# Attention factors read from PSUM: a second exponential on ACT in a four-layer graph network

**Profiler page.** How to read it: one execution, slowest core, us unless ns; L and a number is a source line. 1 busy time by engine, 2 the same in 40 slices (tenths; PEclk the granted TensorE clock), 3 DMA queues, 4 the chain that set the end, 5 groups by cost and what they waited for, 6 DMA issues and landing times. The chain is left out here.

```text
span 4302.8 us, 62945 instructions
## 1 busy us (share of the span) xinstructions
PE 2855.5 (66%) x19910; PEld 2542.4 (59%) x19911; DVE 2983.0 (69%) x7075; ACT 1294.5 (30%) x1568; POOL 2650.9 (62%) x2665
## 2 busy tenths in 40 slices
PE   3676667666746656666657466666666657997688
PEld 2566656665635555555556355565555547887566
DVE  4767776777666666666565577777777777996545
ACT  2323232323234444444441223222222313443100
POOL 3777777777537777777771477777777733554000
PEclk7566656665666676777679677777877768998799
DMA  2222222222234555545551233333333314541453
GB/s 73 61 62 62 60 61 60 60 58 58 49 77 118 140 143 138 137 129 140 144 145 55 79 105 105 104 105 104 104 104 105 104 54 98 116 114 46 117 181 88
DMA packets 163300, 415.61 MB, mean 97 GB/s; under 512 B 61299, under 2 KB 88271, under 8 KB 156840
## 3 DMA queue, kind: packets, MB, share of 16 engines
q0 software_dynamic: 95296, 224.30, 18.8%
q1 hardware_dynamic: 64404, 187.52, 16.5%
q10 hardware_dynamic: 3432, 1.61, 0.1%
HBM read 345.77 MB, written 67.48 MB: 96 GB/s over the span
## 5 line engine op out<-in xcount | busy, mean ns | idle before, releaser
L558 POOL DMA_INDIRECT e21G<-table,e21src x858 | 824.3, 961 | 391.0 <-issue 254.3
L558 POOL DMA_INDIRECT e0G<-table,e0src x858 | 821.4, 957 | 325.4 <-issue 251.2
L1533 POOL DMA_INDIRECT t1G<-table,t1idx x806 | 762.3, 946 | 324.9 <-issue 241.3
L1608 PE MATMUL t1psW<-t1CO,t1G 128*128 128x192 f32 x1612 | 443.8, 440 | 206.1 <-issue 181.0
L1608 PEld LDWEIGHTS t1psW<-t1CO,t1G 128*128 128x128 f32 x1612 | 379.2, 264 | 212.7 <-issue 182.9
L591 PE MATMUL e0psQ<-Q,e0OT 121*128 x1716 | 306.8, 317 | 39.5 <-issue 35.0
L591 PEld LDWEIGHTS e0psQ<-Q,e0OT 121*128 121x128 f32 x1716 | 304.7, 281 | 45.0 <-issue 45.0
L598 PE MATMUL e21psQ<-Q,e21OT 121*128 x1716 | 242.7, 289 | 98.5 <-DVE e21G L843 59.0
L1859 DVE TENSOR_TENSOR t1AT<-t1AT,t1psW 128x192 f32 x186 | 65.1, 350 | 342.7 <-PE t1psW L1608 342.5
L2287 POOL TENSOR_TENSOR e22Z<-e22Z,e22C 121x847 f32<-121x847 f32 (+1 forms) x104 | 200.2, 1956 | 166.3 <-ACT e22Z L2278 166.3
L598 PEld LDWEIGHTS e21psQ<-Q,e21OT 121*128 121x128 f32 x1716 | 208.7, 194 | 133.2 <-DVE e21G L843 88.1
(11 more groups left out here) (453 smaller groups left out, 5925.5 us busy)
## 6 DMA issues: line engine op xcount, KB each, us to landing
e22C<-counts SPq DMA_DIRECT2D x26, 1487.0 KB
llC<-planes SPq DMA_DIRECT2D x52, 743.5 KB
Q<-in_type_p SPq DMA_DIRECT2D x62, 416.0 KB
counts<-X SPq DMA_DIRECT2D x13, 1487.0 KB
planes<-SKIP SPq DMA_DIRECT2D x26, 743.5 KB
counts<-RES SPq DMA_DIRECT2D x13, 1487.0 KB
e0G<-table,e0src POOLq DMA_INDIRECT x858
e21G<-table,e21src POOLq DMA_INDIRECT x858
```

The costliest lines, as they stand in the source:

```text
L558: nc.gpsimd.indirect_dma_start(out=G[:, u, t, 0:width], out_offset=None, in_=table, in_offset=bass.IndirectOffsetOnAxis(ap=src[:, u, t:t + ...
L1533: nc.gpsimd.indirect_dma_start(out=G[:, q % 2, t, :], out_offset=None, in_=table, in_offset=bass.IndirectOffsetOnAxis(ap=idx[:, q * GT + t ...
L1608: mmi = nc.tensor.matmul(psW[:, k % 2, 0:WIN * NBAS], G[:, q % 2, t, :], CO[:, k % 2, i].rearrange("p b w -> p (b w)"), start=(i == 0), st ...
```

**Starting point.**

| | us |
|---|---|
| median of three runs | 4309.91 |
| the profiled execution's own time | 4304.6 |
| its span | 4302.8 |
| TensorE matmuls busy | 2855.5 |
| DVE busy | 2983.0 |
| ACT busy | 1294.5 |
| GpSimd busy | 2650.9 |
| first exponential of e0 to its last | 112.7 to 1188.2 |
| first exponential of e21 to its last | 2459.7 to 3503.8 |

**Computes.**

```python
alpha = jnp.einsum('ehc,ehc->eh', q[dst], k[src]) / np.sqrt(ch)
m = jax.ops.segment_max(alpha, dst, num_segments=n)
ea = jnp.exp(alpha - jax.lax.stop_gradient(m)[dst])
denom = jax.ops.segment_sum(ea, dst, num_segments=n)
attn = ea / (denom[dst] + EPS)
out = jax.ops.segment_sum(attn[:, :, None] * v[src], dst, num_segments=n)
```

**Change tried.** ACT writes the exponentials first into `factors`, a view of the first bank of psT with 33 x H elements a partition, then into G as before. DVE waits for the first and reads the factors there. TensorE waits for the second ahead of its sums.

```diff
+        factors = psT[:, 0, 0:T * H].rearrange("p (t h) -> p t h", h=H)
...
                     pe.wait_ge(S["sums_free"], s + 1)
+                    pe.wait_ge(S["weights_done"], s + 1)
...
                     act.wait_ge(S["diff_ready"], s + 1)
+                    nc.scalar.activation(factors.rearrange("p t h -> p h t"), A[:], ACT.Exp).then_inc(S["factors_made"], 1)
                     nc.scalar.activation(G[:, u, :, wo:wo + H].rearrange("p t h -> p h t"), A[:], ACT.Exp).then_inc(S["weights_done"], 1)
                     one_hot(s + 1)
...
-                    dve.wait_ge(S["weights_done"], s + 1)
+                    dve.wait_ge(S["factors_made"], s + 1)
                     for b, tiles in enumerate(BATCH):
                         t0, t1 = tiles[0], tiles[-1] + 1
                         v = G[:, u, t0:t1, vo:vo + D].rearrange("p t (h c) -> p t h c", h=H)
-                        V.tensor_tensor(v, v, bc(G[:, u, t0:t1, wo:wo + H].unsqueeze(3), [128, t1 - t0, H, C]), ALU.mult).then_inc(S["values_ready"], 1)
+                        V.tensor_tensor(v, v, bc(factors[:, t0:t1, :].unsqueeze(3), [128, t1 - t0, H, C]), ALU.mult).then_inc(S["values_ready"], 1)
```

More of the change, by code:

```diff
@@ L505, in attention_pass @@
         numbers = psT[:, 1, 512 - BN:512]
+        factors = psT[:, 0, 0:T * H].rearrange("p (t h) -> p t h", h=H)
         names = ("waited", "rows_wanted", "scores_made", "edges_in", "edges_used", "slots_free", "spread_ready", "spread_free", "targets_ready", "ends_ready",
-                 "ends_turned", "local_ready", "local_turned", "local_taken", "picked", "distance_taken", "carry_ready", "carry_turned", "diff_ready", "weights_done", "values_ready",
+                 "ends_turned", "local_ready", "local_turned", "local_taken", "picked", "distance_taken", "carry_ready", "carry_turned", "diff_ready", "factors_made", "weights_done", "values_ready",
                  "sums_done", "sums_free", "merge_ready", "merge_done", "pe_waited", "consts", "squared", "one_set", "act_waited", "exp_wanted", "exp_made", "root_wanted", "rooted", "row_ready")
```

**Outcome.** New time over old: 1.0029, so close to no change.

With the change the kernel took 4319.21 us in the median of 15 runs (4312.91 to 4324.53), against 4309.23 us before (15 runs, 4299.58 to 4313.04). The ratio is 1.0029, 95% interval 1.0021 to 1.0037: slower by 12.5 us, 9 to 16 us. The ratio is worked out from all runs and is not that of the two medians, which lie 10.0 us apart. The profiled execution's span was 4320.6 us against 4302.8.

The account below looks back on a forecast made before the run. The prediction took TensorE, paced by ACT's squares, to bound the second pass and DVE the first. Second pass +9 and first pass -4 gave +5 us on 4309.91, so 4315 us, 8 times in 10 between 4303 and 4326 us.

Parts of the forecast that it names:

- The mechanism in the second pass: Second pass, 26 steps: ACT's added exponential delays the squares pacing TensorE's picks, so steps end later; 8 to 12 us.
- The delay itself: Second pass, ACT ahead of the squares: the added PSUM exponential takes between 0.3 and 0.46 us a step.
- DVE's gain is worth nothing in the second pass: Second pass: DVE's products start a little earlier, maybe faster, but DVE then only waits longer for TensorE.
- In the first pass DVE is the limit: First pass: DVE's gain would be about 7 us; with TensorE close behind, 3 to 5 us gained.
- the nine matches: First pass: TensorE's sums end at 736.36, the last match starts near 737.0, leaving 0.1 to 0.2 us a step.
- The product's gain from PSUM: First pass, DVE's products reading PSUM: 23 ns a product, 0.2 us a step, scaled from a match.
- +9 -4 = +5 us: Whole kernel: second pass 9 us longer, first pass 4 us shorter, on 4309.91 us.
- the likeliest case, within 0.2%: Whole kernel: time within 0.2% of before, chance 0.55; slower by over 0.2% 0.33, faster 0.12.

Follow-up runs that it names:

- e21G: Not a run: the buffer G in the second attention pass (e21), into which ACT scatters the exponentials.
- e21A: Not a run: the buffer A in the second attention pass (e21), which ACT's exponential into G reads.

**Why the prediction was right or wrong.**

The kernel went from 4309.23 to 4319.21 us, ratio 1.0029 (1.0021 to 1.0037). The main cause: ACT runs the added exponential ahead of the squares that pace TensorE's picks, and TensorE starts its sums behind the last pick. In the second attention pass the squares and with them the sums start 0.31 us later in a step, and the pass takes 1056.3 instead of 1044.2 us. With that exponential alone, and DVE's products reading the values in SBUF as before, the kernel was 12.9 us slower. With all of the change, but the exponential into SBUF cut up and moved into ACT's idle times between the squares, it was 4.7 us faster than before.

- The mechanism in the second pass was forecast and held: whatever ACT does ahead of the squares moves the end of the step. It was put at 8 to 12 us; the change in that pass alone cost 11.2 us (7 to 15) by the times and 9.3 us by its trace, and the trace of the whole change shows 12.1 us. The delay itself came out at the low end, 0.31 us, since the exponential into PSUM takes ACT at the squares' rate: 7.7 us. Another 3.5 us are sums that last 10.59 instead of 10.45 us, which the forecast did not have and whose cause stays open. That the total came out as high in the forecast's range is so far luck.
- That DVE's gain is worth nothing in the second pass held too. Its products were 15 ns shorter and its 4.4 us of waiting for exponentials vanished; the matches' waiting for the sums grew from 89.2 to 113.1 us.
- The step that failed: "In the first pass DVE is the limit", and so 3 to 5 us gained. The pass was 2.8 us longer, and with the change in it alone the kernel was 5.6 us slower (2 to 9). The forecast looked only at the nine matches, which hardly wait for TensorE (1.1 us in all before), and from the one step shown took all to be alike. But behind the sums TensorE makes the next step's scores, and before the change DVE waited for them for 101.9 us in 12 of the 26 steps, 8.5 us each. In these steps a gain on DVE only lengthens that wait (to 106.6 us), and the 0.27 us by which their sums start later goes into the step (38.07 to 38.35 us in the mean). Only the steps in which DVE also finishes two blocks could gain, and in the mean they hardly did (48.38 to 48.31 us, less than two traces of an unchanged first pass differ): four of twelve got 0.3 us shorter, and four others took 48.8 to 49.2 us and held waits of 0.3 to 0.6 us for the sums.
- The product's gain from PSUM was put at 23 ns, by scaling from a match; it is 15 ns (697 to 682). In plain proportion the match's 645 ns for 484 elements make 682 ns for 512, which is what was measured; how the forecast came to 23 ns it doesn't say.
- The size of the whole: +9 -4 = +5 us was forecast, about 12.5 us measured. By the traces the first pass, 2.8 us lost instead of 4 gained, makes most of the difference, and the second, 12.1 us instead of 9, the rest. The time lay in the range; the likeliest case, within 0.2%, was not what came.

The Trainium skill, page "ScalarE: Activation LUTs", "Step-by-step: what each stage is for", says that writing to PSUM is faster for ScalarE (ACT) than writing to SBUF. The traces agree for this pattern: 395 ns against 649 ns for the same 264 exponentials, which in SBUF are scattered; results that lie side by side in SBUF cost no more per element than those in PSUM (0.82 and 0.84 ns). Being the faster one did not help, as it came on top of the other and not in its place.

**What to carry to other kernels.**

Before an instruction is added to an engine that is mostly idle (ACT was busy 30% of the span), look at what stands behind it in that engine's order: here squares that TensorE waited for, so 0.3 us of ACT became 0.3 us of every step. A copy that only a later consumer needs can go into the idle holes of the pacing work, as it did here; behind that work was not tried. And when an engine hardly waits in one group of instructions, look at all its waits in the step, and at each kind of step by itself, before calling it the limit.

**What the hardware showed besides.**

The cost of an exponential on ACT depended on how its results lie. Three more of ACT's groups, the first two from the kernel with G's exponential in the holes, the last from the kernel before:

```profile
L639 ACT ACTIVATE e21G<-e21A 128x88 f32<-128x88 f32 x78 | 27.6, 354 | 0.0
L639 ACT ACTIVATE e0G<-e0A 128x44 f32<-128x44 f32 x78 | 21.5, 275 | 0.0
...
L637 ACT ACTIVATE e21OT<-e21OT,e21one 121x4224 f32<-121x4224 f32 x27 | 103.0, 3816 | 3.2
```

Into PSUM, with results 16 or 32 bytes apart, an exponential grew from 284 ns for 132 elements a partition to 395 ns for 264, 0.84 ns an element. Into G, with results 584 bytes apart, it grew from 275 ns for 44 to 427 ns for 132, and with 1092 bytes from 354 ns for 88 to 649 ns for 264: 1.7 ns an element in both. The squares, which read PSUM and write adjacent results into SBUF, grew from 363 ns at 128 to 678 ns at 512 elements, 0.82 ns; the last row above reads SBUF and writes adjacent results there at 0.90 ns an element with all that the instruction costs. So it was the scatter in SBUF that doubled the cost of an element, and not SBUF as such; PSUM with steps of 16 and 32 bytes showed no penalty on ACT. On SBUF this fits the Trainium skill, page "SBUF — State Buffer", section "Door 1: The DMA port swizzle", by which each access that crosses to another 16-byte line pays a penalty.

TensorE's sums start at the lower clock level and end at the higher, in every step of both passes. The kernel before, TensorE at L615 in stretches around one step's sums (busy of PE and of weight loads, then granted clock, DMA share, GB/s):

```profile
2715.00:2720.00 5.00, 2.96 (x12) 2.96 (x13) 0.50 0.36 105
2720.00:2725.00 5.00, 5.00 (x41) 5.00 (x40) 0.97 0.37 109
2725.00:2730.00 5.00, 2.01 (x17) 1.79 (x15) 1.00 0.35 105
```

At 0.50 (1.2 GHz) 12 records took 2.96 us, at 0.97 (close to 2.4 GHz) 41 took 5.00 us. In the three kernels whose second pass had both exponentials ahead of the squares, the mean clock within its sums was 0.79 and the sums lasted 10.55 to 10.59 us; in the three with only one there 0.80 to 0.81 and 10.39 to 10.45 us. The first pass shows no such order: 10.20 to 10.33 us with both ahead, 10.18 to 10.32 us with one. That clock and length of the sums go together is shown; that the second exponential lowers the clock is not.
